# Three stage borders of a four-stage transformer kernel in another order: butterfly steps per pair, Hadamard mixing around the router's rows, and where layer-norm statistics are taken

**Trace summary.** One profiled execution on the slowest core, in us unless ns is written; L12 is line 12 of the kernel. 1 busy time (PEld: TensorE's weight loads), 2 busy tenths in 40 slices (PEclk: granted clock), 3 DMA queues, 4 the chain that ended last, 5 costly groups with the idle time before them and its releaser, 6 DMA issues. The chain is left out here.

```text
span 2200.7 us, 25742 instructions
## 1 busy us (share of the span) xinstructions
PE 1932.2 (88%) x9052; PEld 1401.5 (64%) x9052; DVE 1354.6 (62%) x2773; ACT 982.3 (45%) x2080; POOL 680.9 (31%) x460
## 2 busy tenths in 40 slices
PE   5788877888628858999999999999679999999998
PEld 4445444444317447777888888888447777777776
DVE  6866798767761346676777777777663433434334
ACT  4766676766534025555555555555332212122121
POOL 0112122121300024454565556555302222322222
PEclk7999999999969969999999999999889999999999
DMA  7001001010061155554555554554100000000002
GB/s 258 17 13 52 12 1 52 13 48 6 1 220 63 42 152 154 167 169 128 152 159 149 142 168 131 164 146 115 50 15 21 23 29 15 29 16 28 29 1 77
DMA packets 73581, 177.53 MB, mean 81 GB/s; under 512 B 8304, under 2 KB 34160, under 8 KB 67696
## 3 DMA queue, kind: packets, MB, share of 16 engines
q1 hardware_dynamic: 70656, 166.13, 25.4%
q10 hardware_dynamic: 2800, 9.77, 1.2%
HBM read 98.80 MB, written 26.74 MB: 57 GB/s over the span
## 5 line engine op out<-in xcount | busy, mean ns | idle before, releaser
L1175 POOL TENSOR_SCALAR x_expo<-x_expo,x_rsums 128x512 f32<-128x512 f32 x256 | 400.6, 1572 | 346.7 <-DVE x_rsums L1419 346.1
L1325 ACT ACTIVATE x_expo<-x_score_ps,x_neg_max 128x512 f32<-128x512 f32 x256 | 176.5, 689 | 207.6 <-DVE x_neg_max L1414 207.5
L399 ACT ACTIVATE g_expo<-g_expo,g_neg_max 128x512 f32<-128x512 f32 x256 | 183.9, 718 | 134.4 <-DVE g_neg_max L559 133.8
L306 PEld LDWEIGHTS g_turn_ps<-ident,g_expo 128*128 128x128 f32 x1024 | 116.9, 147 | 186.8 <-DVE g_probs_t L498 142.5
L1830 DVE SCALAR_TENSOR_TENSOR f_z<-f_up_ps,f_scale_now,f_silu 128x512 f32<-128x512 f32 x64 | 48.0, 750 | 303.1 <-PE f_up_ps L1679 294.7
L306 PE MATMUL g_turn_ps<-ident,g_expo 128*128 128x128 f32 x1024 | 173.2, 296 | 64.9 <-DVE g_probs_t L498 59.3
L1628 POOL TENSOR_TENSOR f_z_low<-f_z,f_z_high 128x512 fp32r<-128x512 f32 x64 | 83.4, 1303 | 455.5 <-ACT f_z_high L1755 455.5
L1465 DVE TENSOR_TENSOR x_probs_low<-x_turn_ps,x_probs_high 128x512 fp32r<-128x512 f32 x256 | 176.5, 689 | 63.7 <-ACT x_probs_high L1358 63.2
L1414 DVE TENSOR_REDUCE x_neg_max<-x_score_ps 128x1 f32<-128x512 f32 x256 | 169.8, 685 | 43.4 <-PE x_score_ps L1188 41.7
L1262 PE MATMUL x_out_ps<-x_o_now,x_latent_high 128*128 128x512 f32 x512 | 192.5, 417 | 4.3 <-DVE x_res L1479 2.3
L1837 DVE TENSOR_TENSOR x_res<-x_res,f_down_ps 128x512 f32<-128x512 f32 x256 | 172.0, 685 | 29.2 <-PE f_down_ps L1690 28.7
(11 more groups left out here) (210 smaller groups left out, 4086.8 us busy)
## 6 DMA issues: line engine op xcount, KB each, us to landing
x_k_stack<-x_k_made SPq DMA_DIRECT2D x128, 256.0 KB, 4.8
x_o_now<-o_split SPq DMA_DIRECT2D x24, 1024.0 KB, 4.9
x_q_stack<-x_q_made SPq DMA_DIRECT2D x128, 128.0 KB, 2.4
x_w_now<-w_split SPq DMA_DIRECT2D x24, 640.0 KB, 4.1
o_split<-x_o_now SPq DMA_DIRECT2D x8, 1024.0 KB, 7.7
f_raw<-in_up_gate SPq DMA_DIRECT2D x16, 512.0 KB, 3.7
w_split<-x_w_now SPq DMA_DIRECT2D x8, 640.0 KB, 4.9
x_res<-in_x SPq DMA_DIRECT2D x4, 1024.0 KB, 14.8
```

The lines of the kernel that those rows point to most:

```text
L306: last = pe.transpose(out[:, c * P:(c + 1) * P], expo[:, i % NE, c * P:(c + 1) * P], ident[:, :])
L399: act.activation(expo[:, n % NE, :], expo[:, n % NE, :], ACT.Exp, bias=neg_max[:, n % 8:n % 8 + 1], scale=-1.0, accum_out=sums[:, n // PT ...
L1175: pool.tensor_scalar(expo[:, n % NE, :], expo[:, n % NE, :], rsums[:, n % 8:n % 8 + 1], None, ALU.mult).then_inc(probs_ready, 1)
L1325: act.activation(expo[:, n % NE, :], score_ps[n % 2][:, :], ACT.Exp, bias=neg_max[:, n % 8:n % 8 + 1], accum_out=sums[:, n % 8:n % 8 + 1]) ...
```

**Starting point.**

| what | us |
|---|---|
| median of 3 runs | 2200.98 |
| range of the runs | 2200.76 to 2206.19 |
| the profiled execution's own time | 2202.53 |
| its span in the profile | 2200.7 |
| PE busy | 1932.2 (88%) |
| DVE busy | 1354.6 (62%) |
| ACT busy | 982.3 (45%) |
| POOL busy | 680.9 (31%) |

**Computes.**

```python
x = x + gat(ctx, _layernorm(x), ...)              # two graph-attention layers, 8 heads
x = x + routed_ffn(_layernorm(x), Wr, W1, W2)     # per graph the 64 rows of 512 with the highest logit x @ Wr
x = x + cross_attention(_layernorm(x), ctx, ...)  # 16 heads
x = x + gated_ffn(_layernorm(x), ...)             # ends in fwht(silu(gate) * up * SU_down) @ W_down.T * Wscale_down
...
def fwht(x):                                      # Walsh-Hadamard over 2048 columns, h = 1, 2, 4, ... 1024
    while h < n:
        a, b = (x[:, :, 0, :], x[:, :, 1, :])
        x = jnp.stack([a + b, a - b], axis=2).reshape(-1, n)
        h *= 2
```

**Change tried.** POOL does the eight butterfly steps of a quarter in seven pairs (two steps at the fourth pair), so that the four quarters take 28 pairs, and SP's stores stand after other latent groups. In the router block PE issues both row turns before Hadamard groups 1 to 3 and these before the first gather; ACT does sign group 0 ahead of the normalization and groups 1 to 3 behind it; `d_mixed` has two buffers with a semaphore each; the load of `ffn_w2` is issued after the signs. In cross attention the twelve tiles' statistics of graphs 1 to 3 are taken one per step at j = 1 to 12, the variances at j = 13, the root at j = 14 and the inverse at j = 15.

```diff
@@ graph attention, SP @@
-                if n % 2 and n // 2 + 1 < B:
+                if n in (1, 2, 4):
                     butterflies.store(sp, n // 2)
                     butterflies.load(sp, n // 2 + 1)
@@ graph attention, POOL @@
-                butterflies.step(pool, pair // butterflies.STEPS, pair % butterflies.STEPS)
+                s, at = divmod(pair, SPREAD)          # SPREAD = 7
+                for n in range(at + (at > 3), at + (at > 2) + 1):
+                    if s < B:
+                        butterflies.step(pool, s, n)
@@ DownWeights @@
-        self.mixed = sb("d_mixed", [P, self.K, D])
+        self.mixed = sb("d_mixed", [P, 2, self.K, D])
...
     def sign(self, act, g):
         if g == 0:
             act.wait_ge(self.small_loaded, 32)
-        else:
-            act.wait_ge(self.stored, 16 * g)
+        if g >= 2:
+            act.wait_ge(self.stored[g % 2], 16 * (g // 2))
@@ router, PE @@
             down_weights.matmuls(pe, 0)
             rows(0)
-            down_weights.matmuls(pe, 1)
             rows(1)
-            down_weights.matmuls(pe, 2)
+            for g in range(1, 4):
+                down_weights.matmuls(pe, g)
             gather(0)
-            down_weights.matmuls(pe, 3)
             gather(1)
@@ router, ACT @@
+            down_weights.sign(act, 0)
             normalize(0)
-            down_weights.sign(act, 0)
             normalize(1)
+            for g in range(1, 4):
+                down_weights.sign(act, g)
             act.dma_start(ffn_w2[:, :, :], d["ffn_w2"]).then_inc(w2_loaded, 16)
-            down_weights.sign(act, 1)
             add_y(0)
-            down_weights.sign(act, 2)
             copy_picks(0)
-            down_weights.sign(act, 3)
             add_y(1)
             copy_picks(1)
@@ cross attention, ACT @@
-                    if j == -6:
+                    if j == T - NT + 2:
                         root(1, slice(NT, T))
@@ cross attention, DVE @@
-                    if -9 <= j < -6:
-                        own_statistics(slice(NT * (j + 10), NT * (j + 11)))
-                    if j == -6:
+                    if 1 <= j <= T - NT:
+                        own_statistics(slice(NT + j - 1, NT + j))
+                    if j == T - NT + 1:
                         variances(1, others)
-                    if j == -4:
+                    if j == T - NT + 3:
                         inverse_roots(1, others)
```

More of the change, by code:

```diff
@@ L171, in gat_step @@
         butterflies = DownButterflies(sem, d["down_t"], d["down_turned"], d["down_scale"], room, sb)
+        SPREAD = 7
         block = ctx.enter_context(nc.Block())
@@ L629, in __init__ @@
         self.turned = sb("d_turned", [P, 2, self.K, D])
-        self.mixed = sb("d_mixed", [P, self.K, D])
+        self.mixed = sb("d_mixed", [P, 2, self.K, D])
         self.hadamard, self.signs = sb("d_hadamard", [P, P]), sb("d_signs", [P, KF])
         self.small_loaded, self.loaded = sem("d_small_loaded"), [sem("d_loaded0"), sem("d_loaded1")]
-        self.filled, self.signed, self.stored = sem("d_filled"), sem("d_signed"), sem("d_stored")
+        self.filled, self.signed = sem("d_filled"), sem("d_signed")
+        self.stored = [sem("d_stored0"), sem("d_stored1")]
     def load_small(self, sp):
@@ L646, in store @@
         sp.wait_ge(self.signed, self.K * (g + 1))
-        sp.dma_start(self.target[:, g * self.K:(g + 1) * self.K, :], self.mixed[:, :, :]).then_inc(self.stored, 16)
+        sp.dma_start(self.target[:, g * self.K:(g + 1) * self.K, :], self.mixed[:, g % 2, :, :]
+                     ).then_inc(self.stored[g % 2], 16)
     def group(self, g):
@@ L664, in sign @@
             act.wait_ge(self.small_loaded, 32)
-        else:
-            act.wait_ge(self.stored, 16 * g)
+        if g >= 2:
+            act.wait_ge(self.stored[g % 2], 16 * (g // 2))
         for k in self.group(g):
             act.wait_ge(self.filled, k + 1)
-            act.activation(self.mixed[:, k % self.K, :], self.ps[k % 2][:, :], ACT.Copy,
+            act.activation(self.mixed[:, g % 2, k % self.K, :], self.ps[k % 2][:, :], ACT.Copy,
                            scale=self.signs[:, k:k + 1]).then_inc(self.signed, 1)
@@ L741, in _ @@
                 down_weights.store(sp, g)
-            sp.wait_ge(down_weights.stored, 64)
+            for n in range(2):
+                sp.wait_ge(down_weights.stored[n], 32)
         @block.tensor
```

**Forecast.** The prediction took latency and waits to set the time at borders where no engine is full: 2201.0 - 10 (first border) - 14 (router) + 1.5 (cross attention) gave 2178.5 us, between 2171 and 2187.

**Effect.** Run time went down by 0.92%.

| | us |
|---|---|
| before, median of 4 runs | 2203.59 (2200.76 to 2206.28) |
| changed, median of 4 runs | 2183.10 (2182.50 to 2184.47) |
| ratio, 95% interval | 0.9908 (0.9890 to 0.9926) |
| profiled execution, before and changed | 2202.53 and 2182.74 (spans 2200.7 and 2180.9) |

A forecast was written before the change was run, and what follows sets the result against it.

The forecast's parts named there:

- First border: End of attention: every engine waits for POOL's last butterfly store; only a 0.5 to 1 us barrier stays, giving 10 us.
- Router: Router block: from normalization's unchanged end to the second copy of picked rows, 35 us instead of 49, saving 14 us.
- The load of the second expert weight: Router block: ffn_w2's load starts 25 us later and still has the expert's first half to land in.
- Cross attention: Start saves perhaps 1 us; twelve DVE operations and two 1.28 us table loads return; net 1.5 us lost.
- Attention: Stage ahead of the first border: the forecast sum has no term for a change in its end.
- the two borders: End of attention and router block, forecast to give 10 us and 14 us.
- The way to the other side: Butterflies delay latent loads behind SP's stores; table loads and statistics stall softmax every step: 2210 us; slower has chance 0.02.

**Why the prediction was right, and what it missed.**

The forecast was 2178.5 us, 22.5 less than before, in 2171 to 2187; measured were 2183.1, 20.5 less by the medians. Of the 4.6 us between 2178.5 and 2183.1, 2.6 are the kernel before itself, whose median was 2201.0 when the forecast was made and 2203.6 with a fourth run. The main cause of the outcome is that two waits for stores of a weight's transform no longer stand on the path: at the end of attention 10.54 us, and in the router block, which became 14.09 us shorter (ACT waited 13.49 and 2.39 us for stores there, and now waits 4.16). In the two traces these two stretches make 24.6 us; 5.3 us came back as a later end of attention (2.24) and a longer cross attention (3.01), less 0.4 in the last stage.

**First border, forecast 10 us: right.** The reasoning was that every engine waited for the store of the last butterfly and that only the barrier would stay. DVE's wait fell from 10.87 to 0.33 us, the store is issued 38.7 us ahead of attention's last addition, and with the old butterflies put back alone the wait was 11.24 us and the kernel 7.5 us slower. (Cross attention was 3.1 us shorter in that kernel's trace, which hides a part of the border's 10.9.)

**Router, forecast 14 us: right, with one of its causes not named.** Three things were claimed. That signs of group 0 ahead of the normalization cost nothing: it ended 28.0 us into the block, before 28.2. That Hadamard groups 1 to 3 would take about 19 us from there, 5 of them a wait of group 3 for its load and a store: the first gather started after 19.6 (630.00 to 649.60), with a wait of 4.16 for the store, and the load's 2.38 inside the same time. That gathers and the copy between would take 15.5: it was 15.5 (649.60 to 665.06). Together 35.1 us, where the forecast had taken 35 (its terms add up to 34.5) instead of 49. With the old router block put back alone the stretch to the first expert matmul was 80.70 us against 67.13.

What the forecast did not say is why the old order waited 13.49 us for a store. That store left 0.7 us behind the 4096 KB load of the second expert weight and took 19.1 us to land, where the same store takes 7.8 in the changed kernel. Had it taken 7.9 in the old order, the wait would have been 2.3 us instead of 13.49: by this estimate from the two traces, moving the load alone might have brought some 11 of the 14 us. That kernel was not run, nor was the old order with two buffers. What was run is the new order and the later load with a single buffer: the stretch took 77.92 us, 3.3 less than before and 10.8 more than with two buffers. So in the new order the second buffer is needed; how the gain would divide in the old order stays open. (The same router block took 67.13 to 69.96 us in five traces, so the 10.8 could be 8.) The single buffer made ACT wait 7.91 and 3.92 us for stores, and after each wait the matmuls ran at half clock (signs 1.7 us apart instead of about 0.95).

**The load of the second expert weight, forecast to be free where it stands now: right, and more than that.** Nothing waited for it, and issued 28 us earlier in the block, ahead of the long run of matmuls and signs, it made no difference to the block (67.14 against 67.13). What the forecast missed is that its old place had a price, as said above.

**Cross attention, forecast 1.5 us lost: the term that was mis-sized, and its reason was wrong.** The start did gain (0.47 us from the first statistics to the first maximum, where 1 was forecast; 0.64 in the kernel with the statistics early and only variances, root and inverse late, so it is not the statistics that count there). The price was to be DVE operations and two table loads of 1.28 us between exponentials. The changed kernel shows the loads:

```profile
881.05 1.28 ACT L1311 ACT_TABLE_LOAD   x1
882.35 0.21 ACT L1311 ACTIVATE x_std<-x_std 128x12 f32<-128x12 f32 x1
882.58 1.28 ACT L1330 ACT_TABLE_LOAD   x1
883.88 0.69 ACT L1330 ACTIVATE x_expo<-x_score_ps,x_neg_max 128x512 f32<-128x512 f32 x1
```

PE did not wait for them: the steps around them take 27.0 us per eight tiles with and without. The Trainium skill (ScalarE: Activation LUTs, What ACT_TABLE_LOAD costs) gives about 1283 ns for such a load, and the trace agrees; it adds a drain of about 1380 ns to each switch, of which the trace shows nothing, as the first load begins 0.01 us after the activation before it has ended (881.04). What the changed kernel lost, 3.01 us net, is half-clock matmuls: in tiles 24 to 32 the clock was 0.94 and they took 28.6 us; in three other kernels with the same late work it was 1.00 and they took 27.0. Over the whole of cross attention, five traces with 54.6 us at half clock took 790.3 to 790.7 us, two of them with early and three with late statistics; the changed kernel had 58.0 at half clock. At the same share of half clock, then, the late place shows no loss at all. This is how a fall looks on PE, the same two instruction groups behind the same wait of 1.41 us, in the changed kernel

```profile
892.46 2.07 PE L1239 MATMUL x_side_ps<-x_wo_t,x_kckv 128*128 128x512 f32 x2 [1.41 <-DVE x_w_now L1442]
894.33 1.76 PE L1252 MATMUL x_turn_ps<-ident,x_expo 128*128 128x128 f32 x8
```

and in the kernel with one buffer, late statistics as well:

```profile
901.91 1.12 PE L1239 MATMUL x_side_ps<-x_wo_t,x_kckv 128*128 128x512 f32 x2 [1.41 <-DVE x_w_now L1442]
902.88 1.04 PE L1252 MATMUL x_turn_ps<-ident,x_expo 128*128 128x128 f32 x8
```

The Trainium skill (TensorE: Matmul & The Clock Gate, What's actually happening) says that the window in which the clock's monitor looks at the array runs freely and does not restart with the kernel. By that, work that is the same on either side can meet a fall of the clock or miss it, and these two traces agree with that.

Whether the late place makes such a fall likelier is not settled: two of five traces with late statistics had 58.0 us at half clock, none of the other three had more than 54.6. With the statistics early again the kernel took 2179.36 us, 3.7 less than the changed one. But with only the load of the expert weight moved, and the same long cross attention (793.52 us), it took 2179.61; and with early statistics and late root it took 2175.30. Edits that change no wait on the path move these medians by as much.

**Attention, forecast unchanged: it ended 2.24 us later, and nothing ties that to the change.** Over eight traces its end lies between 599.08 and 601.79; with the new butterflies 599.08, 599.49, 600.24, 600.30, 600.34 and 601.67, with the old 599.43 and 601.79. The forecast had no term for how far the same stretch differs from trace to trace, and the trace of before was among the early ones. Its 2.24 us and the 1.5 us that cross attention lost beyond the forecast, less what the two borders and the last stage gave beyond it, make the distance between 22.5 forecast and 19.8 in the traces.

**The way to the other side**, 2210 us, was that denser butterflies would hold up the latents' loads behind SP's stores and softmax would stall at each step. Neither shows: PE's list of waits in attention names no transfer, and at full clock the steps of cross attention hold their 27.0 us per eight tiles.

**What to carry to other kernels.**

At a border between stages, look at what the barrier waits for: work that nobody needs yet, spread to the very end of a stage, costs what of it is left behind the stage's last result plus its store, here 4.5 and 5.3 us. When a side job is moved off the path, ask for its buffer as well as its order; here the new order with one buffer brought 3.3 us and the second buffer 10.8 on top. When a wait is for a store, ask also why the store takes so long: here a large load had been issued just ahead of it. And put stretches against stretches, in several traces: attention, with the same code in six of them, ended at times that differed by 2.6 us, and one pair of traces would have charged that to the change.

**What the runs showed of the hardware that was not expected.**

A transfer issued from ACT went out well before the work written ahead of it had been done: the load written behind sixteen normalizations was issued at 618.98, when five had been started, and the last ended at 627.4.

A 1024 KB store issued 0.7 us behind a 4096 KB load, and from another queue, took 19.1 and 18.5 us to land in the two kernels with the old router block, and 15.7 in the changed kernel, where nothing waits for it; the store of group 0 without the load beside it took 7.8 to 8.0 us in five traces.

The granted clock fell and rose in otherwise identical stretches. It was 0.93 in tiles 8 to 16 of the changed kernel and 1.00 in the kernel with the old router, at 25.5 and 23.8 us. In the router block of the kernel with the statistics early again, a gather of 7.31 us took 8.13, a part of it at half clock, and the store that group 3 waits for 9.1 instead of 7.9; the stretch was 69.96 instead of 67.13 us.
